# First attention: one full-height mask product per diagonal block, and two constants of the order's estimate

## The chip, the cores and the metric

The kernel runs on all 8 cores of one Trainium2 chip, in one launch. Cores 0 to 3 hold the first batch element, cores 4 to 7 the second; the four cores of a batch each finish a quarter of its tokens. The metric is the device time of the slowest core in microseconds. All times below are of one profiled execution, core 0, unless a run's time is meant.

## The reference, cut to what matters

A block of a transformer with adaptive layer norm, on x of 2 x 2048 x 256:

```python
h = layernorm(x) * (1 + ca) + sa
q, k, v = split_heads(h @ W.T + b)              # 16 heads of 16 features
scores = q @ k.T                                # no scale
scores = where(tril, scores, -inf)              # the causal mask
x = x + ga * (h + softmax(scores) @ v)
h = layernorm(x) * (1 + cb) + sb                # then rmsnorm
x = x + gb * (second attention with rotary keys, then a mixture of 8 experts)
```

The change concerns the first attention alone, where every core computes all 16 heads over all 2048 tokens of its batch element.

## The kernel before, in words

There are five stages, each a function: `project1` (q, k and v of the first attention), `attention1`, `project2`, `attention2` and `experts`. A stage starts when the one before it has ended on all engines.

`attention1` works through 4 groups of heads (g = 0 to 3, four heads each), and in each through 4 chunks of queries (c = 0 to 3, 512 queries each). A chunk (g, c) sees 4c + 4 tiles of 128 keys (kt). The last four of them lie on the diagonal, where the first query that a key tile serves is `first_query`, so their products have 512, 384, 256 and 128 columns. The steps are:

- **R** (L813): raw scores in the other orientation, queries on partitions, for the row maxima alone. The two halves of the array's rows work on one head each (two 64-row products). VectorE reads them at once: `tensor_reduce` (L761) for whole blocks, `tensor_tensor_reduce` with the causal tile (L765) for diagonal ones. Chunk c has 8(c + 1) of these steps.
- **F** (L771): VectorE joins the maxima of a chunk. **M** (L818): TensorE turns them, VectorE negates them (L776, tile `neg`), and SyncE stores them by four DMAs (L673) into a spare row of the queries. Every score of the chunk waits for these DMAs (L825).
- **S** (L832): scores with keys on partitions, a 128-row product into one of NS = 3 PSUM banks; ScalarE reads the bank with the exponential (L740). In a diagonal tile the mask is added in PSUM (L835): two products of 64 rows, each for one half of the 128 queries, as `after_half` (the value -1e30 where a key comes after a query) times `eye_half`. The letter **D** below means such an S with its mask.
- **V** (L849): probabilities times values, 8 products in four column strips of 32, for the four heads of one key tile. A ring of four tiles of probabilities lies between S and V.
- **E** (L747) and **O** (L855, L785 to L787): the chunk's output is copied, turned and divided by its sums, then added on GpSimd (L717, L721, L724).
- **norm, modulate, moments, scale** (`normalise`, L407 to L444): VectorE's work on the layer norm that follows, for the chunks 0 to 2. They are put into the order right behind the step O of (3, 2) (L624), and VectorE takes them where they stand in the order. The powers go to GpSimd (L453).

TensorE works in three shapes: 128 rows for S, M and O, 64 rows for R and the old mask, column strips of 32 for V.

All engines run the same list `program`, each taking its own part of it. `order()` writes it when the kernel is built: a greedy planner with a clock of its own, the class `Estimate`. Among the lists that could go next (maxima, scores, values, turned outputs) it takes those whose start lies within 0.1 of the soonest, and among those the one that another engine needs most. `SWITCH` is what the estimate adds to the start of a step that has another shape than the step before it (`MODES`); a further constant is what a diagonal tile's mask adds. The list depends on these constants alone and on no input.

Of the kernel before, what the change touches and what calls it, by code (L numbers as in the profile page):

```python
# [8 lines left out]
BF16 = mybir.dt.bfloat16  # L9
ACT = mybir.ActivationFunctionType  # L10
# [15 lines left out]
P = 128  # L26
KT = C // P
GT = 512
# [39 lines left out]
def project1(nc, d, m):  # L68
# [5 lines left out]
    with ExitStack() as ctx:  # L74
        sb = lambda n, s, t=FP32: ctx.enter_context(nc.sbuf_tensor("p1_" + n, s, t))
# [4 lines left out]
        x, h = sb("x", [P, XS, NTILE, C]), sb("h", [P, HS, NTILE, C])  # L80
# [6 lines left out]
        halves, own_diag, own_causal = sb("halves", [P, 2, 2, P]), sb("own_diag", [P, P]), m.own_causal  # L87
# [14 lines left out]
        w_high, w_ready, cast, filled = sem("w_high"), sem("w_ready"), sem("cast"), sem("filled")  # L102
# [121 lines left out]
        @block.scalar  # L224
        def _(act):
            for step, n, *rest in program:
                if step == "silu":
                    act.wait_ge(c_loaded, 16)
                    act.activation(cE[:, :], cT[:, :], ACT.Exp, scale=-1.0).then_inc(c_exp, 1)
                if step == "mod":  # L230
                    v = 2 * n
                    bank = mod_bank(n)
                    act.wait_ge(mod_psum, n + 1)
                    act.activation(m.mod[:, v, :], bank[:, 0:C], ACT.Identity, bias=1.0 if v == 4 else 0.0)
                    act.activation(m.mod[:, v + 1, :], bank[:, C:2 * C], ACT.Identity, bias=1.0 if v == 0 else 0.0).then_inc(mod_read, 1)
                if step == "W":
                    act.wait_ge(w_loaded, 16)
                    act.activation(w_hi[:, :, :], w_st, ACT.Copy).then_inc(w_high, 1)
                if step == "T":
                    for k in range(KT):  # L240
                        act.wait_ge(t_psum, KT * n + k + 1)
                        act.activation(hT_hi[:, n % 2, k, :], pT[:, k, :], ACT.Copy).then_inc(hi_ready, 1)
                if step == "Q":
                    g, = rest
                    use = QK * n + g
                    if use == 0:
                        act.wait_ge(bias_loaded, 32)
                    act.wait_ge(qk_psum, use + 1)
                    act.wait_ge(qk_stored[use % RING], 32 * (use // RING))
                    act.activation(qk_hi[:, use % RING, :], pQK[:, use % RING, :], ACT.Identity, bias=m.bqk[:, g:g + 1]).then_inc(qk_hi_ready, 1)  # L250
                if step == "cast":
                    act.wait_ge(rest_loaded, 16 * 6)
                    act.activation(m.own_after[:, :], own_diag[:, :], ACT.Copy)
                    act.activation(m.eye_half[:, :, :], halves[:, 0], ACT.Copy)
                    act.activation(m.after_half[:, :, :], halves[:, 1], ACT.Copy).then_inc(cast, 1)

        @block.vector
        def _(dve):
# [197 lines left out]
def attention1(nc, d, m):  # L456
# [6 lines left out]
    with ExitStack() as ctx:  # L463
        sb = lambda n, s, t=FP32: ctx.enter_context(nc.sbuf_tensor("a1_" + n, s, t))
        sem = lambda n: nc.alloc_semaphore("a1_" + n)
        NS, NR = 3, 2
        HALF = P // 2
# [11 lines left out]
        pS = ctx.enter_context(nc.psum_tensor("a1_pS", [P, NS, GT], FP32))  # L479
# [23 lines left out]
        class Estimate:  # L503


            MODES = {"S": P, "R": 64, "V": 32, "M": P, "O": P}
            CYCLE, LATENCY, HANDOVER, SWITCH = 1 / 2400, 0.2, 0.1, 0.06
            WINDOW, WARM = 3.413, 0.39

            def __init__(self):  # L510
# [33 lines left out]
            def issue(self, item):  # L544
                step, g, c = item[:3]
                if step == "F":
                    self.dve += 0.2
                    self.full = self.dve + self.HANDOVER
                    return
                if step == "E":  # L550
                    self.act = max(self.act, self.pe + self.LATENCY) + 0.6
                    self.copied = self.act + self.HANDOVER
                    return
                at = self.ready(item)
                self.mode = self.MODES[step]
                slow, cycle = self.slow, self.CYCLE * self.slow
                if step == "S":
                    n, diagonal = GT - first_query(c, item[3]), item[3] >= 4 * c
                    self.stream(at, 1, n + P * diagonal)
                    end = at + max(cycle * n, 0.06) + 0.015 + 0.08 * diagonal * slow  # L560
                    self.rows_free, self.pe = [end, end], end - 0.015
                    self.act = max(self.act, end + self.LATENCY) + 0.1 + n / 1200
                    self.s_free[self.s_used % NS] = self.act + self.HANDOVER
                    self.exp["V", g, c, item[3]] = self.act + self.HANDOVER
                    self.s_used += 1
                elif step == "V":
                    self.stream(at, 4, GT - first_query(c, item[3]))
                    end = at + 4 * cycle * (GT - first_query(c, item[3])) + 0.1
                    self.rows_free, self.pe = [end, end], end - 0.08
                else:  # L570
                    if step == "R":
                        n, diagonal = (GT, False) if item[5] < c else (P * (item[4] + 1), True)
                        self.stream(at, 1, n)
                        end, work = at + max(cycle * n, 0.06) + 0.08 * slow, 0.12 + 0.14 * diagonal + n / 480
                    else:
                        self.stream(at, 1, 2 * P if step == "M" else 8 * P)
                        end, work = (at + 0.12 + 0.1 * slow, 0.35) if step == "M" else (at + 0.2 + 0.25 * slow, 0.75)
                    self.rows_free, self.pe = [end, end], end - 0.05 * (step == "R")
                    self.dve = max(self.dve, end + self.LATENCY) + work
                    self.r_free[self.r_used % NR] = self.dve + self.HANDOVER  # L580
                    self.r_used += 1
                    if step == "M":
                        self.shift[g, c] = self.dve + 2.5
# [207 lines left out]
        def _(pe):  # L791
            for item in program:
# [7 lines left out]
                if step == "R":  # L800
# [5 lines left out]
                    n = GT if kc < c else P * (t + 1)  # L806
                    at = c * GT + P * t
# [3 lines left out]
                    for half in range(2):  # L811
                        rows64 = slice(HALF * half, HALF * half + HALF)
                        mm = pe.matmul(pR[:, bank, half, 0:n], q[g % 2][half][rows64, j, at:at + P], key[g % 2][rows64, j, GT * kc:GT * kc + n],  # L813
                                       start=True, stop=True)
# [4 lines left out]
                if step == "S":  # L819
                    _, _, _, kt, h = item  # L820
                    n = HG * score_step(g, c, kt) + h
                    at = first_query(c, kt)

                    if kt == 0 and h == 0:
                        pe.wait_ge(neg_stored[c % 2], NEG_STORES * (chunk(g, c) // 2 + 1))  # L825

                    if n >= NS:
                        pe.wait_ge(exp_ready, n - NS + 1)
                    row = HALF * (h % 2)
                    rows64 = slice(row, row + HALF)  # L830
                    diagonal = kt >= 4 * c
                    mm = pe.matmul(pS[:, n % NS, at:GT], key[g % 2][:, h // 2, P * kt:P * kt + P],  # L832
                                   q[g % 2][h % 2][:, h // 2, c * GT + at:(c + 1) * GT], start=True, stop=not diagonal)
                    for part in range(2) if diagonal else ():
                        mm = pe.matmul(pS[:, n % NS, at + HALF * part:at + HALF * part + HALF], m.after_half[rows64, part, :],  # L835
                                       m.eye_half[rows64, part, HALF * part:HALF * part + HALF], start=False, stop=part == 1)
                    mm.then_inc(s_psum, 1)
                if step == "V":
                    _, _, _, kt = item
                    n = score_step(g, c, kt)  # L840
                    at = first_query(c, kt)
# [6 lines left out]
                    for h in range(HG):  # L848
                        mm = pe.matmul(pO[32 * h:32 * h + 32, at:GT], val[g % 2][:, kt, h, :], prob[:, n % 4, h, at:GT],  # L849
                                       start=(kt == 0), stop=kt == 4 * c + 3)  # L850
# [926 lines left out]
def adaln_moe_kernel(nc, d):  # L1777
# [4 lines left out]
    m = Resident()  # L1782
    m.result_stored = nc.alloc_semaphore("result_stored")
    with ExitStack() as ctx:
# [2 lines left out]
        m.bqk, m.bv = sb("bqk", [P, 2 * KT]), sb("bv", [P, C])  # L1787
        m.wln, m.ebias = sb("wln", [P, 2, KT]), sb("ebias", [P, E])
        m.eye_half, m.after_half = sb("eye_half", [P, 2, P], BF16), sb("after_half", [P, 2, P], BF16)
        m.mod, m.minus_half = sb("mod", [P, 6, C]), sb("minus_half", [P, NTILE])  # L1790
        m.xin_own, m.x1_own = sb("xin_own", [P, NTILE, C]), sb("x1_own", [P, NTILE, C])

# [119 lines left out]
```

## Time and profile before

| | us |
|---|---|
| median of the runs | 1119.59 |
| lowest and highest run | 1116.93, 1169.94 |
| span of the profiled execution, slowest core | 1115.6 |
| spans of the eight cores | 1095.3 to 1115.6 |
| first attention in it, first score to last turned output | 100.8 to 659.5 |
| DVE busy, ACT busy, POOL busy over the span | 682.9, 487.1, 248.5 |

For the profiled execution the span is given and no time of its own beside it; the median of the runs lies 4.0 us above that span. Rows are read so: a row of the timeline has the start, the time from the first start to the last end, the engine, the line and the tiles, and how many instructions are merged in it; in brackets stands how long the engine was idle before it, and what ended that. The modelled end of a product overlaps the start of the next, so steps on TensorE are measured from start to start.

### The profile page before, as it was taken

The numbers are of one execution on the slowest core, as the hardware profiler recorded it, in microseconds if no ns is written. First come the engines' busy times: TensorE is split into PE (matmuls) and PEld (weight loads), VectorE is DVE, ScalarE is ACT, GpSimd is POOL, SyncE is SP. The second block draws the span as 40 slices with busy tenths as digits, with TensorE's granted clock in tenths as the row PEclk, the third lists the DMA queues.
The fourth block names the chain that finished last, engine by engine and source line by source line (L and its number), as shares of the span: only waits on it lengthen the run. The fifth ranks groups of instructions, "written<-read, shape, count | busy, mean of one in ns | idle before, by whom it ended". The sixth has DMA issues, their size and how long they took to land. (4 is left out here: it accounts for less than half of the span.)

```text
span 1115.6 us, 14852 instructions; the slowest of 8 cores (1095.3 to 1115.6 us)
## 1 busy us (share of the span) xinstructions
PE 1016.9 (91%) x5600; PEld 538.4 (48%) x5604; DVE 682.9 (61%) x1395; ACT 487.1 (44%) x1011; POOL 248.5 (22%) x178
## 2 busy tenths in 40 slices
PE   4777989999999999999999986889999999999487
PEld 2663433334444344443444344633754657565276
DVE  5966776666777676767774728566341663610747
ACT  2221424476665656766566852100233433444231
POOL 4434000000100001000000223440352744645200
PEclk8775675899999999999999977955558996967789
DMA  6585820002700044002000010632002020000000
GB/s 179 177 248 85 158 34 1 1 1 30 86 1 2 2 59 57 1 1 70 1 1 1 1 47 29 169 95 73 1 1 58 1 58 1 1 2 1 0 1 20
DMA packets 31367, 48.95 MB, mean 44 GB/s; under 512 B 5664, under 2 KB 18112, under 8 KB 29888
## 3 DMA queue, kind: packets, MB, share of 16 engines
q1 hardware_dynamic: 31296, 48.01, 19.5%
q8 instruction: 44, 0.72, 0.3%
q14 instruction: 27, 0.22, 0.1%
HBM read 31.48 MB, written 13.11 MB: 40 GB/s over the span
## 5 line engine op out<-in xcount | busy, mean ns | idle before, releaser
L740 ACT ACTIVATE a_prob<-a_pS 128x512 f32<-128x512 f32 (+3 forms) x640 | 319.8, 535 | 241.4 <-PE a_pS L835 126.7
L761 DVE TENSOR_REDUCE a_rowmax<-a_pR 128x2 f32<-128x1024 f32 x192 | 231.1, 1224 | 89.5 <-PE a_pR L813 88.4
L832 PE MATMUL a_pS<-a_q,a_key 128*128 128x512 f32 (+3 forms) x640 | 264.6, 457 | 5.0 <-DMA a_q<-a_neg 2.9
L832 PEld LDWEIGHTS a_pS<-a_q,a_key 128*128 128x128 f32 x640 | 116.9, 195 | 138.3 <-ACT a_prob L740 68.5
L1355 ACT ACTIVATE a_prob<-a_pS 128x32 f32<-128x32 f32 (+15 forms) x256 | 94.8, 396 | 185.0 <-PE a_pS L1455 178.2
L813 PE MATMUL a_pR<-a_key,a_q 64*128 64x512 f32 (+3 forms) x640 | 164.4, 497 | 2.7 <-DVE a_rowmax L761 2.4
L849 PE MATMUL a_pO<-a_prob,a_val 128*32 128x512 f32 (+3 forms) x1280 | 155.7, 562 | 0.0
L765 DVE CUSTOM_DVE_ANT_0 a_pR<-a_pR,causal 128x128 f32<-128x128 f32 (+3 forms) x256 | 120.4, 514 | 43.1 <-PE a_pR L813 42.3
L1333 POOL TENSOR_TENSOR a_zsum<-a_zsum,a_prob 128x128 f32<-128x128 f32 (+12 forms) x52 | 108.9, 2094 | 158.6 <-ACT a_prob L1355 158.2
L717 POOL TENSOR_TENSOR a_out<-a_out,mod 128x256 f32<-128x256 f32 x16 | 11.7, 732 | 512.5 <-DVE a_out L787 512.5
L813 PEld LDWEIGHTS a_pR<-a_key,a_q 64*128 64x128 f32 x640 | 68.8, 200 | 100.8 <-issue 47.1
L1454 PE MATMUL a_pS<-q_both,key_hi 128*128 128x32 f32 (+15 forms) x256 | 106.0, 420 | 0.0
L1379 DVE TENSOR_REDUCE a_rowmax<-a_pR 128x1 f32<-128x512 f32 x96 | 64.6, 689 | 60.8 <-PE a_pR L1427 60.7
L1455 PE MATMUL a_pS<-q_shift,key_lo 128*128 128x32 f32 (+15 forms) x256 | 93.4, 371 | 0.0
L1427 PE MATMUL a_pR<-key_hi,q_shift 64*128 64x512 f32 x160 | 81.1, 649 | 0.4 <-DVE a_rowmax L1381 0.4
L1381 DVE CUSTOM_DVE_ANT_0 a_pR<-a_pR,own_causal 128x512 f32<-128x512 f32 x64 | 44.2, 703 | 34.3 <-PE a_pR L1427 34.2
L1455 PEld LDWEIGHTS a_pS<-q_shift,key_lo 128*128 128x128 f32 x256 | 63.8, 249 | 0.7
L1454 PEld LDWEIGHTS a_pS<-q_both,key_hi 128*128 128x128 f32 x256 | 61.1, 239 | 5.3
L1400 DVE RECIPROCAL a_pR<-a_pR 128x512 f32<-128x512 f32 x4 | 13.5, 3367 | 78.9 <-PE a_pR L1490 78.9
L835 PE MATMUL a_pS<-eye_half,after_half 64*128 64x64 bf16 x512 | 59.6, 198 | 0.0
L835 PEld LDWEIGHTS a_pS<-eye_half,after_half 64*128 64x128 bf16 x512 | 28.6, 95 | 42.9 <-issue 30.4
L1467 PE MATMUL a_pO<-a_prob,lat 128*32 128x32 f32 (+15 forms) x512 | 46.7, 460 | 1.4 <-ACT a_prob L1355 0.9
(240 smaller groups left out, 1077.7 us busy)
## 6 DMA issues: line engine op xcount, KB each, us to landing
a_key<-mid_qk SPq DMA_DIRECT2D x18, 256.0 KB, 9.6
a_q<-mid_qk SPq DMA_DIRECT2D x18, 256.0 KB, 17.6
mid_qk<-p_qk_hi SPq DMA_DIRECT2D x16, 256.0 KB, 3.7
mid_qk<-p_qk_lo SPq DMA_DIRECT2D x16, 256.0 KB, 4.6
p_x<-in_x_dram SPq DMA_DIRECT2D x4, 512.0 KB, 10.0
mid_u<-p_x SPq DMA_DIRECT2D x4, 512.0 KB, 4.4
p_x<-mid_u SPq DMA_DIRECT2D x4, 512.0 KB, 10.6
q_both<-mid_q SPq DMA_DIRECT2D x8, 256.0 KB, 5.4
```

The lines of the kernel that those rows point to most:

```text
L740: act.activation(prob[:, n % 4, h, at:GT], pS[:, (HG * n + h) % NS, at:GT], ACT.Exp).then_inc(exp_ready, 1)
L761: dve.tensor_reduce(rowmax[:, c % 2, :, j, t, kc], pR[:, bank, :, 0:n], axis=AX.X, op=ALU.max).then_inc(r_read, 1)
L765: last = dve.tensor_tensor_reduce(out=pR[:, bank, half, 0:n], in0=pR[:, bank, half, 0:n], in1=m.causal[:, GT - n:GT], scale=1.0, scalar=-3 ...
L813: mm = pe.matmul(pR[:, bank, half, 0:n], q[g % 2][half][rows64, j, at:at + P], key[g % 2][rows64, j, GT * kc:GT * kc + n], start=True, sto ...
L832: mm = pe.matmul(pS[:, n % NS, at:GT], key[g % 2][:, h // 2, P * kt:P * kt + P], q[g % 2][h % 2][:, h // 2, c * GT + at:(c + 1) * GT], sta ...
L835: mm = pe.matmul(pS[:, n % NS, at + HALF * part:at + HALF * part + HALF], m.after_half[rows64, part, :], m.eye_half[rows64, part, HALF * p ...
L849: mm = pe.matmul(pO[32 * h:32 * h + 32, at:GT], val[g % 2][:, kt, h, :], prob[:, n % 4, h, at:GT], start=(kt == 0), stop=kt == 4 * c + 3)
L1333: pool.tensor_tensor(zsum[:, g % 2, :, at:OWN], zsum[:, g % 2, :, at:OWN], prob[:, slot, :, at:OWN], ALU.add).then_inc(z_added, 1)
L1355: act.activation(prob[:, n % RING, h, at:OWN], pS[:, (HG * n + h) % NS, at:OWN], ACT.Exp, scale=SCALE).then_inc(exp_ready, 1)
L1427: pe.matmul(pR[:, bank, :], q_shift[rows, g % 2, slot(h), P * t:P * t + P], key_hi[rows, GT * kc:GT * kc + GT], start=True, stop=True).the ...
L1454: pe.matmul(pS[:, bank, at:OWN], key_hi[:, keys], q_both[:, g % 2, h, at:OWN], start=False, stop=False, skip_group_check=True)
L1455: pe.matmul(pS[:, bank, at:OWN], key_lo[r][:, keys], q_shift[:, g % 2, h, at:OWN], start=False, stop=True, skip_group_check=True).then_inc ...
```

## The change

In a diagonal tile the two 64-row products become one product of 128 rows and 128 columns. Its operands `eye_full` and `after_full` are cast to bf16 by two further ScalarE instructions in `project1`; the old operands stay, since other places use them. In the planner's estimate `SWITCH` goes from 0.06 to 0.12, and what a diagonal tile adds from 0.08 to 0.06.

```diff
+                    act.activation(m.eye_full[:, :], m.eye[:, :], ACT.Copy)
+                    act.activation(m.after_full[:, :], m.causal[:, GT - P:GT], ACT.Copy).then_inc(cast, 1)
...
-            CYCLE, LATENCY, HANDOVER, SWITCH = 1 / 2400, 0.2, 0.1, 0.06
+            CYCLE, LATENCY, HANDOVER, SWITCH = 1 / 2400, 0.2, 0.1, 0.12
...
-                    end = at + max(cycle * n, 0.06) + 0.015 + 0.08 * diagonal * slow
+                    end = at + max(cycle * n, 0.06) + 0.015 + 0.06 * diagonal * slow
...
-                    row = HALF * (h % 2)
-                    rows64 = slice(row, row + HALF)
                     diagonal = kt >= 4 * c
                     mm = pe.matmul(pS[:, n % NS, at:GT], key[g % 2][:, h // 2, P * kt:P * kt + P],
                                    q[g % 2][h % 2][:, h // 2, c * GT + at:(c + 1) * GT], start=True, stop=not diagonal)
-                    for part in range(2) if diagonal else ():
-                        mm = pe.matmul(pS[:, n % NS, at + HALF * part:at + HALF * part + HALF], m.after_half[rows64, part, :],
-                                       m.eye_half[rows64, part, HALF * part:HALF * part + HALF], start=False, stop=part == 1)
+                    if diagonal:
+                        mm = pe.matmul(pS[:, n % NS, at:at + P], m.after_full[:, :], m.eye_full[:, :], start=False, stop=True)
...
+        m.eye_full, m.after_full = sb("eye_full", [P, P], BF16), sb("after_full", [P, P], BF16)
```

The list that `order()` writes is another one with the new constants. From the scores of chunk (1, 2) to the first of chunk (1, 3) it was (a bar stands where a chunk's scores begin; letters as above)

```
|SRSRSSVRSRSSSVRSRSSSRVSRSSSRVERSSSOSVRSRSSSVRSRSSSVRSRSSSRVSRSSRSVRSRSSSRVDRDDRDVRDRFDDDVDD M RDDRVRDRDDDVR|
```

and it becomes

```
|SSSVVERRSSSOSSSRSRSSVVVRRSSSSRSSRSSRSSRSSRSSRSSVVVVRRSSSSRDDRDDRDDRDDDRDDDRVVVVDDDRRDVERRRRRRFO M RRRRR|
```

Around the last chunk's scores it was `...RFSSSVDD M DDVDDDVDDDVDDDVDDDV|SSSVSSVESSSO(normalise)SVSSSV...`, where (normalise) is the four steps for chunks 0 to 2, and it becomes `...RVVVVDDDRRDVERRRRRRFO(normalise) M|SSSSSSSSSSVVSSSSSV...`. The counts over the whole list:

| | before | changed |
|---|---|---|
| steps of TensorE | 1152 | 1152 |
| neighbours of another shape in `MODES` | 809 | 495 |
| ... with the 64-row mask counted as a shape of its own | 1076 | 495 |
| D followed by D, by V, by R, by another | 107, 41, 102, 6 | 152, 24, 68, 12 |
| S by S, R by R, V by V | 176, 17, 4 | 244, 124, 82 |
| runs of four or more S or D ahead of chunk (3, 3) | 1 | 35 |
| runs of five or six R right ahead of a chunk's F | 0 | 6 |

## Rows read from the trace of the kernel before

**Rows 1.** The profile's page: the span, and each engine's busy time.

```profile
span 1115.6 us, 14852 instructions; the slowest of 8 cores (1095.3 to 1115.6 us)
...
PE 1016.9 (91%) x5600; PEld 538.4 (48%) x5604; DVE 682.9 (61%) x1395; ACT 487.1 (44%) x1011; POOL 248.5 (22%) x178
```

**Rows 2.** Windows: length, busy PE, PEld, DVE, ACT, POOL, granted clock, DMA: chunks (0,2), (1,2).

```profile
165.80:224.80 59.00, 58.09 (x246) 22.80 (x246) 37.34 (x75) 25.72 (x49) 0.00 (x0) 0.70 0.00 1
313.50:353.90 40.40, 40.40 (x240) 17.33 (x236) 29.37 (x60) 24.98 (x49) 1.46 (x2) 1.00 0.00 1
```

**Rows 3.** Timeline of PE: diagonal scores of 512 and of 128 columns.

```profile
601.62 0.50 PE L832 MATMUL a_pS<-a_q,a_key 128*128 128x512 f32 x1
602.06 0.23 PE L835 MATMUL a_pS<-eye_half,after_half 64*128 64x64 bf16 x2
602.21 0.50 PE L832 MATMUL a_pS<-a_q,a_key 128*128 128x512 f32 x1
...
612.44 0.33 PE L832 MATMUL a_pS<-a_q,a_key 128*128 128x128 f32 x1
...
612.85 0.33 PE L832 MATMUL a_pS<-a_q,a_key 128*128 128x128 f32 x1
```

**Rows 4.** Timeline of PE: a diagonal score followed by an R.

```profile
282.23 0.38 PE L832 MATMUL a_pS<-a_q,a_key 128*128 128x256 f32 x1
...
282.55 0.49 PE L813 MATMUL a_pR<-a_key,a_q 64*128 64x512 f32 x1
```

**Rows 5.** Timeline of PE: one key tile of plain scores.

```profile
594.26 1.06 PE L849 MATMUL a_pO<-a_prob,a_val 128*32 128x512 f32 x8
595.26 0.50 PE L813 MATMUL a_pR<-a_key,a_q 64*128 64x512 f32 x2
595.69 0.50 PE L832 MATMUL a_pS<-a_q,a_key 128*128 128x512 f32 x1
...
596.54 0.97 PE L832 MATMUL a_pS<-a_q,a_key 128*128 128x512 f32 x3
597.44 1.07 PE L849 MATMUL a_pO<-a_prob,a_val 128*32 128x512 f32 x8
```

**Rows 6.** Timeline of PE in chunk (3, 3): four scores in a row.

```profile
629.10 0.96 PE L832 MATMUL a_pS<-a_q,a_key 128*128 128x512 f32 x3
...
630.70 1.06 PE L849 MATMUL a_pO<-a_prob,a_val 128*32 128x512 f32 x8
```

**Rows 7.** Timeline of DVE: the last maxima of chunk (3, 3).

```profile
595.80 2.36 DVE L761 TENSOR_REDUCE a_rowmax<-a_pR 128x2 f32<-128x1024 f32 x2 [0.66 <-PE a_pR L813]
...
600.11 0.69 DVE L765 CUSTOM_DVE_ANT_0 a_pR<-a_pR,causal 128x512 f32<-128x512 f32 x1
...
601.54 0.22 DVE L771 TENSOR_REDUCE a_fullmax<-a_rowmax 128x16 f32<-128x64 f32 x1
603.12 0.28 DVE L776 TENSOR_SCALAR a_neg<-a_pR 16x128 fp32r<-16x128 f32 x1 [1.36 <-PE a_pR L818]
```

**Rows 8.** Timeline: negated maxima of chunk (0, 3), its first scores.

```profile
220.87 0.28 DVE L776 TENSOR_SCALAR a_neg<-a_pR 16x128 fp32r<-16x128 f32 x1 [3.16 <-PE a_pR L818]
```

**Rows 9.** Timeline of PE: last V of chunk (0, 2), first scores of (0, 3).

```profile
222.23 0.86 PE L849 MATMUL a_pO<-a_prob,a_val 128*32 128x256 f32 x16
...
224.76 0.73 PE L832 MATMUL a_pS<-a_q,a_key 128*128 128x512 f32 x2 [0.72 <-DMA a_q<-a_neg]
```

**Rows 10.** Timeline of DVE: division of (3, 2), first and last of normalise.

```profile
619.21 0.42 DVE L787 TENSOR_TENSOR a_out<-a_pR,a_recip 128x256 f32<-128x256 f32 x1
619.55 1.40 DVE L407 BATCH_NORM_STATS2 p_stats<-p_x 128x6 f32<-128x256 f32 x4
...
644.13 0.87 DVE L444 TENSOR_SCALAR p_x<-p_x,p_root 128x256 f32<-128x256 f32 x3
```

**Rows 11.** Windows: TensorE's granted clock around the wait of chunk (0, 2).

```profile
162.00:196.00 34.00, 31.92 (x80) 12.32 (x78) 21.94 (x35) 12.67 (x23) 0.00 (x0) 0.50 0.00 1
...
224.00:600.00 376.00, 374.89 (x2241) 162.07 (x2240) 272.72 (x556) 236.36 (x472) 21.66 (x35) 1.00 0.16 23
```

More of the change, by code:

```diff
@@ L254, in _ @@
                     act.activation(m.eye_half[:, :, :], halves[:, 0], ACT.Copy)
-                    act.activation(m.after_half[:, :, :], halves[:, 1], ACT.Copy).then_inc(cast, 1)
+                    act.activation(m.after_half[:, :, :], halves[:, 1], ACT.Copy)
+                    act.activation(m.eye_full[:, :], m.eye[:, :], ACT.Copy)
+                    act.activation(m.after_full[:, :], m.causal[:, GT - P:GT], ACT.Copy).then_inc(cast, 1)
         @block.vector
```

## The prediction

> **What bounds the kernel now.** I began with the page. TensorE is busy 91% of the span, twice as much as ScalarE [rows 1], but that is an average over five stages. The change touches `attention1` alone, half of the span, so I cut that stage into windows by chunk. In (1,2) TensorE is busy all of 40.40 us, VectorE 29.37 and ScalarE 24.98 [rows 2]: TensorE's own sequence is the path, and a tenth of a microsecond taken off a step there comes off the time. The exception is a chunk's start. Its first score needs the negated maxima, and (0,2) took 59.00 us for about the same work at a mean clock of 0.70. So the order has two prices: what TensorE loses on each step, and how late the maxima come. The change moves both.
>
> **The mask itself.** From one diagonal score to the next of 512 columns is 602.21 - 601.62 = 0.59 us, of 128 columns 0.41 [rows 3]; I take 0.50 as the mean of the four widths. A large part is no streaming: the mask starts 0.44 us after its score. Two plain scores of 512 columns in one run cost less: three of them and the way to V take 0.90 [rows 5], about 0.34 + 0.23 + 0.33. So in one shape a 512-column score costs 0.23. The new mask has 128 columns, a quarter of that, 0.06 us: 0.29 together. For the short widths the two weight loads may bound the pair, so I give all widths 0.25, plus 0.10 for the first of a run and 0.10 for the last.
>
> Before: 107 D-D and 41 D-V at 0.50 = 74 us; 102 D-R at 0.35 = 36 us (0.32 for 256 columns [rows 4]); 6 others, 3 us. That is 113. Changed: 152 D-D at 0.25, with 0.10 on about half as firsts of a run, 0.30 = 46 us; 68 D-R at 0.40 = 27; 36 others at 0.33 = 12. That is 85. **Gain 28 us.** Bounds: 10, if the weight loads and ScalarE's three banks hold the runs of D to 0.42 each; 38, if every D-D is 0.25.
>
> The D-R term rises rather than falls, since before the mask piece and the next R lie in one shape and start 0.01 us apart (the mask is at 282.54 and the R at 282.55 [rows 4]). By the Trainium skill, "TensorE: Matmul & The Clock Gate", Part 3, products in different row groups run at the same time, so a full-height mask gives up such an overlap; this speaks against the change. By that rule alone the 68 D-R would lose 68 x 0.05 = 3 us, which is what the rows above give as well.
>
> **The order.** 314 fewer neighbours differ in shape. A lone R or S costs 0.43 (595.26 to 595.69), inside a run 0.34 at most [rows 5], so a change of shape costs about 0.09. What the D rows above don't hold: S-S from 176 to 244, R-R from 17 to 124, V-V from 4 to 82, 253 in all, x 0.09 = 23 us. Against it stand the longer runs. With three banks a fourth score waits for ScalarE: in (3,3) four scores take 630.70 - 629.10 = 1.60 us where 0.34 + 0.23 + 0.23 + 0.33 = 1.13 would do [rows 6], 0.47 lost. There are 35 such runs where there was 1; short ones on the diagonal wait less, so I charge 20: 9 us. **Net gain 14 us**, bounds 0 (all 35 charged, and VectorE left without work in each run of four V) and 23 (none waits).
>
> **The maxima come late.** In the changed order six R stand between a chunk's last V and its F, before the chunks (0,1), (0,2), (0,3), (1,3), (2,3) and (3,3), and the scores behind them wait. The six, for c = 3, are four whole blocks at 2.36 / 2 = 1.18 us and two diagonal ones at 601.54 - 600.11 = 1.43 [rows 7]: 7.6 us of VectorE. Then F 0.2, the division of O 0.7 (two operations, 619.21 being the second [rows 10]), 1.3 until the negation [rows 7], and from there to the first score 224.76 - 220.87 = 3.9 [rows 8, 9]: **13.7 us**. In it TensorE does eleven R and an O that lay elsewhere before, 11 x 0.43 + 0.6 = 5.3. Net loss 8.4 us at (1,3) and as much at (2,3). At (0,3) it replaces a wait of 224.76 - 223.09 = 1.7 [rows 9]: 6.7. (0,1) and (0,2) have their wait already: 0. At (3,3) only the six R move: 13.7 - 2.6 = 11. **Loss 34 us**, bounds 20 (VectorE has half the six behind it when V ends) and 45 (it has a backlog of two).
>
> **The normalise steps pass in front of M.** They follow O of (3,2) in the list, and M of (3,3) now stands behind O, where before it was over at 603.12 [rows 7]. VectorE takes its list in order, so the negation queues behind all four steps for three chunks: 619.55 to 645.0, 25.4 us [rows 10]. Behind the negation wait SyncE's four stores, and for them the first score, all exponentials and all V of (3,3). Nothing covers it: TensorE and ScalarE have no other work left in the stage, whereas before they worked on (3,3) at that time. GpSimd's powers lie inside the 25.4. **Loss 25 us**; it can't be much less, since its length is VectorE's own work, and 2 more if its waits for GpSimd show.
>
> **The clock.** After the wait before (0,2) TensorE ran from 162 to 196 at 0.50, the level of 1.2 GHz; from 224 to 600 it was 1.00 [rows 11]. That cost (0,2) 59.0 - 40.4 = 18.6 us [rows 2], less some 3 for the seven R that it has more by the order. Four starts are new or much longer: (0,3), (1,3), (2,3), (3,3). I charge 4 us each, a quarter of that price, because in the changed order V, the step with most columns in the array at once, comes in pairs a few microseconds behind each start, where (0,2) had it late: 16 us. That this lifts the level is my choice, no row shows it. By the same choice (0,2) itself loses less than now: -10. **Loss 6 us**, bounds -10 and 45. By the Trainium skill, "TensorE: Matmul & The Clock Gate", Part 1, an idle array falls to 1.2 GHz and activity lifts it again. By that rule the fall is sure at (3,3), and these rows agree for (0,2) but not for (0,3), whose idle 0.72 us [rows 9] left 1.00.
>
> **The rest.** Two casts of 128 columns on ScalarE in `project1`, during its third block, under the projections: nothing, and 0.6 us if uncovered. No DMA is added. `project2` and later stages are untouched.
>
> **Sum.** -28 - 14 + 34 + 25 + 6 = +23 us. On the span: 1115.6 + 23 = 1138.6. The median of the runs lies 4.0 above the span, so 1119.6 + 23, say **1142 us**, 2% slower. Two per cent, about what a measurement of this kernel can tell from no change, is 22 us: the forecast lies on that line.
>
> **Rivals.**
> 1. *The gain and the waits cancel.* Both gain terms near their upper ends (38 and 23), the waits at the lower (20 and 25), the clock at 0: -16, and up to +10 with middle values: 1104 to 1130, mostly 1120. For it: VectorE's load is 73% in (1,2), so the six R may overlap more than I grant. Against: the 25 us of normalise. Chance 0.30.
> 2. *Shape changes are dear.* If each change of shape costs what lies between a 512-column score and its mask on top of the score's columns, 0.44 - 0.23 = 0.21 us [rows 3, 5], say 0.20, instead of 0.09, then 253 x 0.20 = 51 us instead of 23, with the D term at 38. The sum is -38 - 42 + 34 + 25 + 6 = -15, and with the waits at the lower bound -29: 1090 to 1105. It decides from about 0.14 us a change: 38 + 253 x 0.14 - 9 = 64, the losses' 65. Against it: the 0.43 of a lone step holds a way in and a way out, and so leaves 0.10 for each [rows 5]. **Faster**, chance 0.13, most of it by over 2%.
> 3. *The clock stays low.* After each of the four starts it is 0.50 for as long as before (0,2), 15 us each instead of 4: 1142 + 44 = 1186 at most, 1165 for half of it. For: [rows 11]. Against: four V at once are the densest work there is. Chance 0.14.
> 4. *The change doesn't do what it says*: the full-height mask is no cheaper, gain 10 instead of 28: 1160. Chance 0.05.
>
> My forecast has 0.38. The range, 1110 to 1168, holds it, most of rival 1, rival 4 and the lower half of rival 3; it leaves out rival 2 and the high end of rival 3. Its own range is 1130 to 1155. Chances: faster by over 2% 0.10; within 2% 0.46 (rival 1, the rest of rival 2, a third of the forecast); slower 0.44 (the other two thirds, rivals 3 and 4).
>
> **What would show it.** Right: a gap in TensorE and ScalarE of 29 to 35 us ahead of chunk (3,3), with L407 to L444 on VectorE inside it; four waits of `a_pS L832` for the DMA of `neg` after runs of L813, with VectorE full; 256 mask products whose distance from their score is under 0.3 us at 512 columns. Wrong: chunk (1,2) with its wait not longer than 40.4 us (rivals 1 and 2); a clock of 0.50 for over 20 us behind the waits (rival 3); D-D over 0.42 (rival 4). If VectorE did the normalise steps after the negation, my largest single loss would be gone.

## The result, and the profile after

The changed kernel takes 1145.14 us in the median of its runs (1140.77 to 1148.32), the kernel before 1119.78 in its runs beside them. The ratio is 1.0228 with a 95% interval of 1.0197 to 1.0259: 2.3% slower, 25.4 us in the medians. It is slower clear of the noise; whether by more than 2% the interval leaves open. The forecast was 1142 us, 1110 to 1168. Some executions of any of these kernels are some per cent slower, with a lower granted clock on the cores of one die, so every ratio here leaves them out, while a median is over all runs.

The page of the changed kernel, whose slowest core is now core 4; all rows of it below are of that core, and those of the kernel before are of core 0:

```profile
span 1139.0 us, 14339 instructions; the slowest of 8 cores (1115.7 to 1139.0 us)
...
PE 971.6 (85%) x5344; PEld 538.2 (47%) x5348; DVE 676.5 (59%) x1395; ACT 464.9 (41%) x1013; POOL 248.9 (22%) x178
```

Against [rows 1] TensorE has 256 products and 45 us of busy time less, in a span that is 23 us longer: the mask did get cheaper, and TensorE stands still more. The first attention grew from 558.7 to 584.6 us (581.1 on core 0), so the whole difference lies there.

Windows by chunk tell where. The first three rows are the kernel before, chunks (0,0), (1,0) and (3,2); the columns are those of [rows 2]:

```profile
100.80:125.90 25.10, 25.06 (x113) 11.20 (x113) 18.18 (x43) 7.35 (x17) 0.00 (x0) 0.54 0.82 168
273.10:286.70 13.60, 13.60 (x104) 6.82 (x101) 9.09 (x17) 7.49 (x17) 0.00 (x0) 1.00 1.01 129
...
576.30:614.50 38.20, 38.20 (x228) 15.63 (x224) 21.17 (x36) 24.73 (x49) 1.87 (x3) 1.00 0.00 1
```

The changed kernel, chunks (0,0), (0,2), (1,0), (1,1), (1,2), (1,3) and (3,2):

```profile
99.60:137.30 37.70, 20.83 (x99) 10.46 (x99) 17.75 (x45) 7.21 (x17) 2.83 (x6) 0.58 1.02 176
177.60:230.40 52.80, 47.92 (x233) 21.83 (x233) 36.66 (x75) 23.47 (x49) 1.46 (x2) 0.75 0.00 1
278.00:287.30 9.30, 9.30 (x71) 5.61 (x69) 7.20 (x14) 5.74 (x16) 2.84 (x6) 1.00 0.99 117
287.30:308.40 21.10, 20.95 (x138) 10.17 (x137) 14.68 (x25) 14.42 (x33) 1.48 (x2) 1.00 0.69 83
308.40:357.80 49.40, 43.21 (x254) 20.00 (x253) 37.73 (x77) 24.24 (x52) 2.93 (x4) 0.90 0.00 1
357.80:406.10 48.30, 47.84 (x271) 21.67 (x271) 31.59 (x79) 31.60 (x65) 0.00 (x0) 0.93 0.05 10
...
566.80:641.50 74.70, 40.55 (x244) 18.54 (x242) 59.26 (x153) 24.21 (x52) 9.99 (x12) 0.77 0.00 1
```

(0,0) grew by 12.6 us, (1,2) by 9.0 against [rows 2], (2,2), not shown, by 10.4, and (3,2) by 36.5. The other twelve chunks together lost 43: (1,0) went from 13.6 to 9.3, (1,1) from 26.8 to 21.1, and (0,2) from 59.0 [rows 2] to 52.8. A window holds what the order puts between two chunks' first scores, so a part of such a difference is work that now stands elsewhere: (1,0) has 71 products where it had 104, and its masks explain 16 of the 33. Where a chunk grew, TensorE is busy for a part of the window only.

The timeline of PE shows the two sides. Diagonal scores of 512 columns with their masks, and the next R:

```profile
300.27 0.50 PE L832 MATMUL a_pS<-a_q,a_key 128*128 128x512 f32 x1
300.61 0.23 PE L835 MATMUL a_pS<-eye_full,after_full 128*128 128x128 bf16 x1
300.65 0.48 PE L832 MATMUL a_pS<-a_q,a_key 128*128 128x512 f32 x1
300.97 0.23 PE L835 MATMUL a_pS<-eye_full,after_full 128*128 128x128 bf16 x1
301.01 0.42 PE L832 MATMUL a_pS<-a_q,a_key 128*128 128x384 f32 x1
```

From score to mask it is 0.34 us and then 0.32, where it was 0.44 [rows 3], and from mask to score 0.04, where it was 0.15. The whole step takes 0.38 instead of 0.59 in the first pair and 0.36 in the second.

The end of chunk (3,2) and the first score of (3,3):

```profile
602.82 0.43 PE L848 MATMUL a_pO<-a_prob,a_val 128*32 128x128 f32 x8 [0.37 <-ACT a_prob L742]
603.22 0.50 PE L815 MATMUL a_pR<-a_key,a_q 64*128 64x512 f32 x2
...
609.00 0.80 PE L815 MATMUL a_pR<-a_key,a_q 64*128 64x512 f32 x2 [0.34 <-DVE a_rowmax L763]
610.13 1.11 PE L854 MATMUL a_pR<-eye,a_oT 128*128 128x128 f32 x4 [0.34 <-DVE a_rowmax L763]
611.79 0.37 PE L820 MATMUL a_pR<-eye,a_fullmax 128*16 128x128 f32 x1 [0.54 <-DVE a_fullmax L773]
641.41 5.34 PE L832 MATMUL a_pS<-a_q,a_key 128*128 128x512 f32 x10 [29.25 <-DMA a_q<-a_neg]
```

And VectorE in that time, from the division of O over the first of the normalise steps to the negation:

```profile
611.84 0.42 DVE L789 TENSOR_TENSOR a_out<-a_pR,a_recip 128x256 f32<-128x256 f32 x1
612.18 1.40 DVE L409 BATCH_NORM_STATS2 p_stats<-p_x 128x6 f32<-128x256 f32 x4
...
637.51 0.27 DVE L778 TENSOR_SCALAR a_neg<-a_pR 16x128 fp32r<-16x128 f32 x1
```

Six R at VectorE's pace, F, O, then 25.3 us of normalise ahead of a negation of 0.27 us, and 3.9 us from there to the score: the order of events that the prediction gave.

### The profile page after: what moved, and what is told of

The parts are those of the page before. It is cut to its first block and busy times, and to the rows that moved or that the text cites. A ratio compares the mean times of both kernels' runs of the same rounds, so it can differ in the third digit from the quotient of the medians.

```text
span 1139.0 us, 14339 instructions; the slowest of 8 cores (1115.7 to 1139.0 us)
## 1 busy us (share of the span) xinstructions
PE 971.6 (85%) x5344; PEld 538.2 (47%) x5348; DVE 676.5 (59%) x1395; ACT 464.9 (41%) x1013; POOL 248.9 (22%) x178
## 5 line engine op out<-in xcount | busy, mean ns | idle before, releaser
L742 ACT ACTIVATE a_prob<-a_pS 128x512 f32<-128x512 f32 (+3 forms) x640 | 296.2, 535 | 291.2 <-PE a_pS L832 201.9
L832 PE MATMUL a_pS<-a_q,a_key 128*128 128x512 f32 (+3 forms) x640 | 239.0, 459 | 51.5 <-DMA a_q<-a_neg 44.6
L832 PEld LDWEIGHTS a_pS<-a_q,a_key 128*128 128x128 f32 x640 | 121.9, 205 | 154.1 <-ACT a_prob L742 68.5
L815 PE MATMUL a_pR<-a_key,a_q 64*128 64x512 f32 (+3 forms) x640 | 145.3, 492 | 22.6 <-DVE a_rowmax L763 13.2
L848 PE MATMUL a_pO<-a_prob,a_val 128*32 128x512 f32 (+3 forms) x1280 | 139.8, 557 | 1.5 <-ACT a_prob L742 1.5
L815 PEld LDWEIGHTS a_pR<-a_key,a_q 64*128 64x128 f32 x640 | 61.9, 207 | 99.4 <-issue 36.8
L848 PEld LDWEIGHTS a_pO<-a_prob,a_val 128*32 128x32 f32 x1280 | 34.4, 112 | 66.3 <-issue 41.2
L835 PE MATMUL a_pS<-eye_full,after_full 128*128 128x128 bf16 x256 | 58.7, 235 | 0.0
```

The source lines that it names most:

```text
L742: act.activation(prob[:, n % 4, h, at:GT], pS[:, (HG * n + h) % NS, at:GT], ACT.Exp).then_inc(exp_ready, 1)
```

## The experiments

### What the mask is worth, and what the order costs

`e1_mask_only` takes the changed kernel and puts the old constants back:

```diff
-            CYCLE, LATENCY, HANDOVER, SWITCH = 1 / 2400, 0.2, 0.1, 0.12
+            CYCLE, LATENCY, HANDOVER, SWITCH = 1 / 2400, 0.2, 0.1, 0.06
-                    end = at + max(cycle * n, 0.06) + 0.015 + 0.06 * diagonal * slow
+                    end = at + max(cycle * n, 0.06) + 0.015 + 0.08 * diagonal * slow
```

> The full-height mask product in the written order of the kernel before (both constants of the estimate back at 0.06 and 0.08). Theory (the mask gains, the new order loses): 107 D-D save 0.505 - 0.29 = 0.21 us each, 41 D-V save 0.14, 102 D-R lose 0.03: about 25 us less than before, so near 1095 us; DVE and ACT stay under the PE's load. Rival (the full-height product costs as much as it saves and all that is gained comes from the new order): 1120 us.

Measured: 1088.92 us, ratio to before 0.9719 (0.9696 to 0.9741), a gain of 31 us. Its chunks (1,0) and (1,2), in windows of core 4:

```profile
261.00:272.80 11.80, 11.80 (x78) 6.14 (x74) 8.72 (x18) 6.14 (x16) 0.00 (x0) 1.00 0.79 100
298.40:336.80 38.40, 38.40 (x221) 16.52 (x217) 30.09 (x54) 24.23 (x49) 1.46 (x2) 1.00 0.00 0
```

1.8 and 2.0 us less for the sixteen masks of a chunk than the 13.6 and the 40.4 of before, TensorE busy throughout. The theory holds, and the mask is worth somewhat more than the 25 us expected.

`e2_order_only` is the kernel before with the two constants of the change, the same diff the other way.

> The kernel before with its two 64-row mask products, but with the two constants of the change (0.12 and 0.06), so the written order of the changed kernel. Theory: the changed kernel's time plus what its mask saves there, 152 D-D at 0.21 and 24 D-V at 0.14, less 68 D-R at 0.03: about 33 us above 1145, so 1165 to 1178 us. Rival (the order is neutral or better, the mask is what loses): 1120 us or less.

Measured: 1.0681 of the time before (1.0603 to 1.0758), about 1196 us, from two runs of 1189.92 and 1201.41 us; the median over all four is 1213.55. The direction is the theory's, but the size is half as much again: the full-height mask is worth some 51 us in this order, not 33. Windows of e2, core 0, from inside group 1 to inside group 2, show the part that I had not thought of; the last lies inside the one above it:

```profile
406.00:420.00 14.00, 13.98 (x90) 5.30 (x88) 8.03 (x19) 7.48 (x16) 0.00 (x0) 1.00 0.01 3
420.00:440.00 20.00, 20.00 (x127) 10.28 (x126) 10.82 (x21) 11.20 (x25) 2.88 (x7) 0.82 0.48 64
440.00:460.00 20.00, 20.00 (x113) 8.85 (x114) 10.07 (x19) 10.12 (x23) 1.93 (x3) 0.75 0.82 97
...
439.80:450.00 10.20, 10.20 (x51) 4.57 (x50) 2.50 (x6) 2.61 (x8) 0.61 (x2) 0.50 1.02 120
```

TensorE is busy all of 440 to 460 and is granted 0.75, a mean of its two levels: 0.50 up to 450, behind a stretch in which it was busy as well, and 1.00 from there. That is chunk (2,0) and the first part of (2,1), and in the changed kernel both have 1.00 throughout (406.0 to 436.4). Over 240 to 690 e2 has 0.87, the changed kernel 0.91 over 231 to 641.

### Whether it was two products or the other shape that cost

`e6_mask_two_pieces` is e1 with the mask as two 128-row products of 64 columns:

```diff
-                        mm = pe.matmul(pS[:, n % NS, at:at + P], m.after_full[:, :], m.eye_full[:, :], start=False, stop=True)
+                        for part in range(2):
+                            cols = slice(HALF * part, HALF * part + HALF)
+                            mm = pe.matmul(pS[:, n % NS, at + HALF * part:at + HALF * part + HALF], m.after_full[:, :], m.eye_full[:, cols], start=False, stop=part == 1)
```

> e1_mask_only (order of the kernel before), with the 128-row mask product cut into two of 64 columns each, the same weights loaded twice. Theory (what the old mask cost is the change of shape, not that it was two products): 256 x 0.03 to 0.10 us more than e1_mask_only's 1089, so 1095 to 1115 us, still below 1120. Rival (the number of products and weight loads counts, the shape does not): 1120 us, all of the gain gone.

Measured: 1088.20 us, 0.9707 (0.9672 to 0.9743), the same as e1. Its timeline:

```profile
290.24 0.48 PE L832 MATMUL a_pS<-a_q,a_key 128*128 128x512 f32 x1
290.56 0.23 PE L837 MATMUL a_pS<-eye_full,after_full 128*128 128x64 bf16 x2
290.63 0.48 PE L832 MATMUL a_pS<-a_q,a_key 128*128 128x512 f32 x1
```

Score to score is 0.39 us here with two pieces, against 0.59 with two pieces of 64 rows [rows 3]. Over all such steps of 512 columns in the groups 1 to 3 the medians are 0.41 with two pieces and 0.38 with one (e1). The old mask was dear for its shape; the second product costs about 0.03 us a step, which the whole time doesn't show.

### The normalise steps

`e3_norm_after_m` puts them behind M of (3,3) as well:

```diff
-                if item == ("O", NG - 1, EARLY - 1):
+                if item in (("O", NG - 1, EARLY - 1), ("M", NG - 1, NGRP - 1)) and {("O", NG - 1, EARLY - 1), ("M", NG - 1, NGRP - 1)} <= set(result):
```

> The changed kernel, but the normalise steps of chunks 0 to 2 are put behind both O of (3,2) and M of (3,3) in the written order. Theory: the 29 us in which TensorE and ScalarE stand still ahead of chunk (3,3) shrink to some 4, the normalise steps lie beside the scores again, 25 us less than the changed kernel: 1120 us. Rival (they fill a wait that is there anyway, for the maxima and their DMA): 1145 us.

Measured: 1121.47 us, 1.0010 (0.9984 to 1.0037): 24 us less than the changed kernel. The first score of (3,3), core 4, waits 3.9 us where it waited 29.25:

```profile
610.66 0.37 PE L820 MATMUL a_pR<-eye,a_fullmax 128*16 128x128 f32 x1 [0.54 <-DVE a_fullmax L773]
614.95 5.34 PE L832 MATMUL a_pS<-a_q,a_key 128*128 128x512 f32 x10 [3.92 <-DMA a_q<-a_neg]
```

This run also prices the six late R at (3,3): the last V starts at 601.69 there and the next R at 602.09, so from V's end to the first score it is 12.9 us; the prediction had 13.7.

### The stores of the negated maxima

The changed kernel loses 12.6 us in (0,0). Its timeline, first what SyncE issues, then the first score of (0,1):

```profile
106.06 2.76 SPq L659 DMA_DIRECT2D a_key<-mid_qk  x6
108.86 0.90 SPq L659 DMA_DIRECT2D a_q<-mid_qk  x2
122.54 2.43 SPq L675 DMA_DIRECT2D a_q<-a_neg  x4
...
137.31 2.34 PE L832 MATMUL a_pS<-a_q,a_key 128*128 128x512 f32 x4 [12.37 <-DMA a_q<-a_neg]
```

The kernel before, core 0:

```profile
107.30 0.90 SPq L657 DMA_DIRECT2D a_key<-mid_qk  x2
122.31 2.43 SPq L673 DMA_DIRECT2D a_q<-a_neg  x4
```

SyncE issues two loads for the next group at each V. In the new order all four V of (0,0) stand ahead of M of (0,1), in the old one a single V does. So eight loads of a tile are issued ahead of the four small stores instead of two, and the DMA engines are full (share 1.02 in the window of (0,0), 0.82 before).

`e4_loads_after_m` was meant to hold back six of them. Its condition let all eight pass, so it was the changed kernel once more.

> The changed kernel, but of the tile loads for the next group of heads that SyncE issues at each V, all but the first two wait until the four stores of the negated maxima of chunk (0,1) have been issued. Theory (the stores of 1 to 2 KB lie behind eight large transfers on the DMA engines, 12.4 us of wait before chunk (0,1)): that wait falls to 1 to 3 us and the time by some 10 us, to 1135 us; it may come back in part where the loads now run. Rival (the wait comes from the late maxima or from the loads of the first group, issued earlier still): 1145 us and the wait stays.

Measured: 1144.58 us, 1.0226 (1.0201 to 1.0251). It says nothing about the loads, and shows how well the changed kernel's time repeats: within 0.6 us.

`e8_loads_held` holds all eight:

```diff
+            allowed, owed, opened = 1, 0, False
...
                 if step == "V":
-                    load_some(allowed, 2)
+                    owed += 2
+                if (step == "V" and opened) or item == ("M", 0, 1):
+                    opened |= step == "M"
+                    load_some(allowed, owed)
+                    owed = 0
```

> The changed kernel, but SyncE issues no tile load for the next group of heads until the four stores of the negated maxima of chunk (0,1) are issued; in the changed kernel eight such loads go ahead of them, in the kernel before two. (In the run e4_loads_after_m the condition let all eight pass as in the changed kernel, so that it was a repeat of that kernel.) Theory (the stores wait on the DMA engines behind the eight loads): the 12.4 us of wait before chunk (0,1) falls to 3 us or less, and the time by some 10 us, to 1135 us. Rival (they wait behind the twelve loads for chunks 2 and 3 and the four of u1, issued from 98.6 to 106 us, which stay): the wait shrinks by less than 4 us, 1142 us.

Measured: 1128.36 us, 1.0083 (1.0054 to 1.0112): 17 us less than the changed kernel. The wait on core 4:

```profile
122.31 0.47 PE L819 MATMUL a_pR<-a_key,a_q 64*128 64x128 f32 x2 [0.90 <-DVE a_rowmax L767]
124.04 2.34 PE L836 MATMUL a_pS<-a_q,a_key 128*128 128x512 f32 x4 [1.25 <-DMA a_q<-a_neg]
```

12.37 us became 1.25, which is 11 of the 17 us; 10 had been expected. The rival falls: the sixteen transfers issued up to 105 us stayed and do no harm by then. Whether the stores waited for their turn in SyncE's queue or for room on the full DMA engines, no run separates.

`e5_both` joins e3 and e8.

> e3_norm_after_m and e8_loads_held together: normalise behind M of (3,3), and the loads of the next group behind the stores of (0,1). Theory: the two losses lie in different stretches and add, 1121.5 - 10 = 1111 us. Rival (the held loads come back as a wait for group 1, or the wait before (0,1) has another cause): 1121 us.

Measured: 1101.20 us, 0.9846 (0.9817 to 0.9875). The two losses add (24 and 17 us by themselves); both together are 44 us. With only them gone the changed order beats the kernel before, and it is still 12 us behind e1.

### The tolerance of the planner

The counts of the written order point to a threshold. At SWITCH 0.10 it has 786 changes of shape, at 0.11 it has 505. `choose` compares lists whose start lies within 0.1 of the soonest, and SWITCH is part of that start. Once it exceeds the tolerance, a list of another shape is never near while one of the present shape can start; what VectorE or ScalarE needs is then no longer weighed.

`e10_switch_010` sets SWITCH to 0.10.

> The changed kernel with SWITCH at 0.10 instead of 0.12, the tolerance left at 0.1: by the code 786 changes of shape instead of 495, one R ahead of each F, normalise behind M of (3,3). Theory (the loss sets in where SWITCH passes the tolerance, not in proportion to it): near e1_mask_only, 1085 to 1092 us. Rival (a higher SWITCH costs in proportion, two thirds of the way from 0.06 to 0.12): 1089 + 2/3 x 56 = 1126 us.

Measured: 1091.37 us, 0.9732 (0.9696 to 0.9769). It is a step, not a slope.

`e9_tolerance` keeps SWITCH at 0.12 and widens the tolerance:

```diff
-                near = [items for items, at in zip(lists, starts) if at <= soon + 0.1]
+                near = [items for items, at in zip(lists, starts) if at <= soon + 0.2]
```

> The changed kernel, but the planner takes for near all lists within 0.2 of the soonest start, not 0.1, so that SWITCH at 0.12 lies inside it. By the code its order has 701 changes of shape (809 before, 495 changed), one R ahead of each F, and the maxima of a chunk 26 or more steps ahead of its scores from (1,0) on. Theory (the loss comes from a constant above the tolerance, the gain of fewer changes of shape can be had without it): the mask's gain as in e1_mask_only, 31 us, and some 100 x 0.09 = 9 us more, 1080 to 1089 us. Rival (SWITCH at 0.12 is bad in itself): above 1100 us.

Measured: **1074.65 us**, 0.9604 (0.9574 to 0.9634), 45 us faster than the kernel before and better than all others here. Its chunk (1,2), core 4, against 40.40 [rows 2] and the 49.40 of the changed kernel:

```profile
302.10:337.80 35.70, 35.60 (x214) 15.44 (x210) 26.53 (x69) 23.81 (x49) 1.47 (x2) 1.00 0.00 1
```

`e12_tolerance_old_mask` has that order with the old mask.

> The order of e9_tolerance with the two 64-row mask products of the kernel before. Theory (the mask is worth 0.2 us wherever a D is followed by a D or V, and fewer changes of shape are worth something by themselves): 1075 + 25 to 35 = 1100 to 1110 us, so the order alone gains 10 to 20 us on the kernel before. Rival (the order gains only together with the full-height mask): 1120 us.

Measured: 1111.52 us, 0.9921 (0.9893 to 0.9949). A little outside the expected range above: the order alone gains 9 us on the kernel before, the mask 37 in this order.

### The clock behind the waits

`e11_kept_warm` is e3 with idle products while TensorE waits, `sparse` being the late R and the first scores of the six chunks:

```diff
-                    for _ in range(2 if (g, c) == (0, 0) else 0):
+                    for _ in range(2 if (g, c) == (0, 0) else 4 if item in sparse else 0):
...
+                    for _ in range(24 if item in sparse else 0):
+                        if n >= NS:
+                            pe.wait_ge(exp_ready, n - NS + 1)
+                        pe.matmul(pS[:, n % NS, 0:2 * P], m.eye_half[:, 0, :], m.eye_half[:, :, :], start=True, stop=True)
```

> e3_norm_after_m (1121 us) with idle products of 256 columns of eye_half added where TensorE waits: four ahead of each R in the late runs of maxima, 24 ahead of the first score of the six chunks that wait. Theory (TensorE falls to 1.2 GHz in these waits and the scores behind them run slow, about 4 us for each of the four new starts): the granted clock stays at its higher level there and the time falls by 8 to 16 us, to 1105 to 1113 us. Rival (the clock costs nothing there since ACT bounds the scores behind a wait): 1121 us or a little more.

Measured: 1128.67 us, 1.0078 (1.0055 to 1.0101), 7 us more than e3, a miss. Windows of core 4, first e3's (1,3), nearly whole, then e11's:

```profile
356.00:402.00 46.00, 44.71 (x229) 19.76 (x227) 31.53 (x82) 29.52 (x58) 0.00 (x0) 0.90 0.01 1
```

```profile
368.90:414.70 45.80, 44.93 (x271) 20.87 (x272) 30.49 (x74) 30.87 (x64) 0.00 (x0) 1.00 0.03 4
```

The clock did stay up behind the wait, and the chunk shrank from 48.3 us to 45.8, on core 0 from 49.8 to 45.9. The other starts gained too: (0,3) 1.4 and 3.1 us on the two cores, (2,3) 2.8 and 3.5, but (3,3) only 1.1 and 0.4. And the idle products got in the way ahead of them: (1,2) grew from 49.4 to 55.7, (0,1) from 40.2 to 47.4. One row shows how, the 24 products ahead of the first score, which were granted 0.72 in the mean:

```profile
366.48 3.79 PE L840 MATMUL a_pS<-eye_half 128*128 128x256 bf16 x24
```

So the price of the clock is 1.4 to 3.9 us for three of the starts and about 1 us or less for (3,3), 8 to 11 us for the four on a core, where the prediction had charged 16. This means of saving it costs more. Whether fewer products would pay is open.

## Why the prediction came out as it did

**The sum is near, and two of its terms are off by about as much in opposite directions.** Forecast +23 us, measured +25. Two of the three kinds of loss were foreseen; that the sum comes within 3 us is luck.

- **The normalise steps**, 25 us forecast: the chunk (3,2) is 74.7 us with them and 49.4 in e3, and e3 is 24 us faster. Right in place, mechanism and size.
- **The late maxima**, 13.7 us each and 8.4 net: 12.9 measured from V's end to the first score; (1,2) is 9.0 us longer than before, with the cheaper mask in it, and 11.0 longer than in e1, which has that mask in the old order (38.40). The net loss was thus larger than 8.4: the rest of the chunk gained as well, and how much is not measured apart. The wait did not show as the prediction said, as one wait of the score for the DMA: TensorE's idle time in (1,2), 6.2 of 49.4 us, lies in short pieces, most of them ahead of the late R.
- **The step that failed** is "(0,1) and (0,2) have their wait already: 0". I counted the R ahead of M of (0,1) and not what the new order puts ahead of its stores on SyncE's queue: three more V, and with each two loads. The wait of 12.37 us ended on a DMA, and e8 shows 17 us. The prediction looked at SyncE only for (3,3).
- **The mask**, 28 us: the durations were right. A D-D was put at 0.30 and took 0.38, 0.32, 0.26 and 0.21 us for the four widths in the changed kernel, a mean of 0.29; D-R was put at 0.40 and took 0.37 to 0.48 for 256 to 512 columns, 0.05 more than before in each width, as the prediction had it. One of its signs was missed: at 512 columns the mask starts 0.32 to 0.34 us behind its score, not under 0.3. The mask is worth 31 us in the old order, 37 in e9's and 51 in the changed one. So what it is worth depends on the order: the 152 D-D explain some 33 of the 51 us, and the other 18 came with a lower clock in e2. That the clock caused all of them is argued, not shown.
- **The order**, 14 us net: the prediction had 0.09 us for a change of shape. e12 gains 9 us with 108 fewer in `MODES` (0.08 each), but it has the 64-row mask, and with that counted as a shape of its own only 39 are fewer. e9 and e1 both have the full-height mask: 14 us for 108 (0.13); in their groups 1 to 3, where the clock is 1.00 in both, 364.6 against 352.3 us with 113 fewer (0.11). These orders differ in more than that, so the price is known to 0.08 to 0.13 and no better. How much the changed order gains inside its chunks can only be had as a remainder. e5 has neither the normalise wait nor the loads, and keeps four late starts that I put at 34 us with 6 for the clock. It is 18 us faster than before, so mask and order together gain near 58 if those 40 are right, where 42 was forecast: 16 too little, against the 17 us of the loads that were missing. Without them it comes out alike: e5 is 12 us slower than e1, with the same mask, where the prediction's -14 + 34 + 6 make 26.
- **The clock**, 6 us net: the four starts cost 8 to 11 together (e11), not 16; (0,2) came out 6 us shorter in all on core 4 and 9 on core 0, the work that moved out of it included. So the net is near 2.

**The rivals.** The gains and waits did not cancel. The faster one, dear changes of shape, needed 0.14 us a change, and e9 and e1 show 0.11 to 0.13, nearer to it than the 0.09 of the forecast. It did not come, in part through the 17 us of the loads, which it left out as the forecast did. The clock that stays low is out: 0.90 in the window of (1,2), which holds the wait, and 0.93 in (1,3) behind it. The mask that is no cheaper falls with e1. That V in pairs lifts the clock was called a choice, and no run settles it.

## What to carry to other kernels

A constant in a planner's estimate can be right (0.12 us lies within the 0.08 to 0.13 that a change of shape costs here) and still ruin the order, if it passes a threshold that it is compared with: look at the written order, not only at the constant, and move both together. When an order changes, read each engine's list and SyncE's queue for what now stands ahead of the short instruction that others wait for; here that was 25 us of vector work ahead of a negation, and eight large loads ahead of four small stores. Keep the same array shape for a small correction product between two full-height ones: its shape cost 0.2 us a step, its second product 0.03. Between a full-height product and one of 64 rows it is the other way: there the full-height mask costs 0.05 us more.

## What the runs showed of the hardware

- Two mask products of 128 rows take nearly as long as one (0.41 us and 0.38 from score to score in the median, 512 columns), while the same number in 64 rows took 0.59.
- TensorE can be granted 0.50 for 10.2 us in which it is busy all the time, with no wait ahead of it (e2, 439.8 to 450). The same order with the full-height mask has 1.00 in that chunk. I had tied the fall of the clock to waits alone.
- Four small stores issued 14 us behind the last of eight large loads still came late: 14.8 us from their issue to the score that waited for them (122.54 to 137.31), of which 12.37 us was TensorE's wait; with the loads held behind them that wait was 1.25 us (e8).
